# Feature attention in another order, with its statistics taken during the attention before it, and the last unit of a cross attention in another order

**Trace summary.** The page is one execution under the profiler, slowest core; times in us unless marked ns, Lnnn a source line. Parts: engine busy times, 40 slices in busy tenths (PEclk is TensorE's granted clock), DMA queues, the critical chain, the costliest instruction groups (busy, mean ns, idle before and its releaser), DMA issues. The chain is left out here.

```text
span 2503.6 us, 37856 instructions
## 1 busy us (share of the span) xinstructions
PE 2377.6 (95%) x11266; PEld 1758.1 (70%) x11266; DVE 1730.8 (69%) x3723; ACT 1201.9 (48%) x2348; POOL 164.0 (7%) x278
## 2 busy tenths in 40 slices
PE   7899998789999999999998999999999999999788
PEld 6555546667777778655557777777777777777667
DVE  6577877778877664666757666666666666667763
ACT  3477766333333432477754544444444444444631
POOL 0000000100000000000022010001010101010100
PEclk9899999899999999999999999999999999999899
DMA  5622201000000124433302000000000000001001
GB/s 167 194 76 71 71 11 68 1 1 0 0 0 1 55 101 159 150 96 100 89 30 72 1 13 8 13 13 9 12 17 4 17 4 17 4 8 44 1 13 56
DMA packets 71920, 110.47 MB, mean 44 GB/s; under 512 B 14266, under 2 KB 25274, under 8 KB 71194
## 3 DMA queue, kind: packets, MB, share of 16 engines
q1 hardware_dynamic: 71834, 109.38, 14.4%
HBM read 75.26 MB, written 34.08 MB: 44 GB/s over the span
## 5 line engine op out<-in xcount | busy, mean ns | idle before, releaser
L3277 DVE SCALAR_TENSOR_TENSOR x_res<-xa_out_bank,xa_den,x_res 128x512 f32 (+1 forms) x256 | 191.5, 748 | 152.8 <-PE xa_out_bank L2746 152.6
L3123 ACT ACTIVATE xa_pT_hi<-xa_t_bank 128x512 fp32r<-128x512 f32 x256 | 149.6, 597 | 120.7 <-PE xa_t_bank L2945 120.7
L327 DVE TENSOR_REDUCE l1s_mx<-l1s_max_bank 128x1 f32<-128x512 f32 x256 | 156.5, 682 | 68.7 <-PE l1s_max_bank L185 68.7
L2746 PE MATMUL xa_out_bank<-xa_o_w,xa_o_hi 128*128 128x512 f32 x512 | 173.8, 421 | 27.3 <-DVE x_res L3277 25.8
L3134 ACT ACTIVATE xa_prob<-xa_prob,xa_nmax 128x512 f32<-128x512 f32 x256 | 182.7, 716 | 34.0 <-DVE xa_nmax L3244 34.0
L3226 DVE TENSOR_TENSOR xa_pT_lo<-xa_t_bank,xa_pT_hi 128x512 fp32r<-128x512 f32 x256 | 175.8, 687 | 21.8 <-ACT xa_pT_hi L3123 17.8
L327 DVE TENSOR_REDUCE l0s_mx<-l0s_max_bank 128x1 f32<-128x512 f32 x256 | 156.8, 683 | 46.9 <-PE l0s_max_bank L185 46.8
L3244 DVE CUSTOM_DVE_ANT_0 xa_prob<-xa_s_bank,xa_mask_bias 128x512 f32<-128x512 f32 x256 | 171.1, 687 | 21.7 <-PE xa_s_bank L2746 10.0
L1994 DVE SCALAR_TENSOR_TENSOR ffn_yT<-ffn_y,ffn_ysc,ffn_yT 128x512 f32<-128x512 f32 x176 | 129.7, 748 | 46.7 <-PE ffn_y L1740 46.5
L2945 PE MATMUL xa_t_bank<-ident,xa_prob 128*128 128x128 f32 x1024 | 150.8, 275 | 0.0
L2945 PEld LDWEIGHTS xa_t_bank<-ident,xa_prob 128*128 128x128 f32 x1024 | 121.1, 141 | 38.8 <-issue 17.5
(11 more groups left out here) (503 smaller groups left out, 5776.3 us busy)
## 6 DMA issues: line engine op xcount, KB each, us to landing
l0s_q<-l_q SPq DMA_DIRECT2D x96, 128.0 KB, 2.4
l1s_q<-l_q SPq DMA_DIRECT2D x96, 128.0 KB, 3.0
l1s_k<-l_k SPq DMA_DIRECT2D x96, 128.0 KB, 3.2
l0s_k<-l_k SPq DMA_DIRECT2D x96, 64.0 KB, 2.4
x_res<-in_x_dram SPq DMA_DIRECT2D x4, 1024.0 KB, 9.4
l_q<-l_q_hi SPq DMA_DIRECT2D x16, 256.0 KB, 2.6
l_q<-l_q_lo SPq DMA_DIRECT2D x16, 256.0 KB, 3.2
l_q<-l_hi SPq DMA_DIRECT2D x16, 256.0 KB, 2.1
```

The costliest lines, as they stand in the source:

```text
L327: dve.tensor_reduce(self.mx[:, j // QT, j % QT:j % QT + 1], self.max_bank[j % 3][:], AX.X, ALU.max)\
L2746: last = pe.matmul(bank, w, x, start=(m == 0), stop=(m == len(pairs) - 1))
L3123: act.activation(pT_hi[:, kt % (QT - 1), :], t_bank[kt % 2][:], ACT.Copy).then_inc(pT_hi_done, 1)
L3277: dve.scalar_tensor_tensor(xt, out_bank[:], den[:, r, 2, q:q + 1], xt, ALU.mult, ALU.add)\
```

**Timings so far.**

| what | before |
|---|---|
| time, median of 3 runs (us) | 2508.89 (2507.09 to 2509.14) |
| profiled execution (us) | 2505.33 |
| its span (us) | 2503.6 |
| TensorE matmul busy (us, share of span) | 2377.6, 95% |
| VectorE busy | 1730.8, 69% |
| ScalarE busy | 1201.9, 48% |
| mean granted TensorE clock | 0.981 |

**Reference program.**

```python
def _L0_xattn_ref(teacher_logits, teacher_features, Wq, bq, Wk, bk):
    query = jnp.einsum('bnc,dc->bnd', teacher_features, Wq) + bq
    key = jnp.einsum('bnc,dc->bnd', teacher_features, Wk) + bk
    energy = jnp.einsum('bnd,bmd->bnm', query, key)
    attention = jax.nn.softmax(energy, axis=-1)
    return jnp.einsum('bln,bmn->blm', teacher_logits, attention)
...
x = x + _L0_attn_ref(_layernorm(x, axis=-1), ...)
x = x + _L0_xattn_ref(_layernorm(x, axis=-1), ctx_1024, ...)
x = x + _L0_ffn_ref(_layernorm(x, axis=-1), ...)
x = x + _L1_attn_ref(_layernorm(x, axis=-1), ...)
x = x + _L1_xattn_ref(_layernorm(x, axis=-1), ctx_1024, mask_BxS2_bf1, ...)
x = x + _L1_ffn_ref(_layernorm(x, axis=-1), ...)
```

**Patch.** In layer 0, the layer-norm statistics of tiles 0 to 11 are taken in the last pairs of the self attention (before: tiles 0 to 3), with one square root for all of them, and the unpacking of packed weights there starts six pairs earlier; one more round of that attention's loop is written out. In the feature attention the turned features get two sets of buffers (`xT[b % 2]`, the second, `st.fa_xT1`, laid over room of earlier stages), the tiles of the next batch are turned between the mixing products, each mixing step waits only for its own part of the attention, and statistics, unpacking and normalising stand at other places of VectorE's list. In the last cross attention unit the attended outputs, the turns of weights and the turns of tiles 0 to 5 get another order on all three engines, and the turns of tiles 4 and 5 and of one weight group move into the mixture, whose first steps shift likewise. ScalarE's lists change to match.

```diff
-                        st.fa_norm.root(act, 0, batch_tiles(0))
+                        st.fa_norm.root(act, 0, slice(0, 3 * QT))
...
+                    elif last - 10 <= p < last - 4:
+                        for t in range(2):
+                            st.fa_norm.tile_stats(dve, 2 * (p - last + 10) + t)
                     elif p == last - 4:
-                        for t in range(QT):
-                            st.fa_norm.tile_stats(dve, t)
-                    elif p == last - 3:
-                        st.fa_norm.combine(dve, 0, batch_tiles(0))
+                        st.fa_norm.combine(dve, 0, slice(0, 3 * QT))
...
-        xT_hi = sb("fa_xT_hi", [P, KC, S], F32R)
-        xT_lo = sb("fa_xT_lo", [P, KC, S], F32R)
+        warm = sb("fa_warm", [P, 1], F32)
+        xT = [sb(f"fa_xT0_{part}", [P, KC, S], F32R) for part in ("hi", "lo")], st.fa_xT1
...
                 def mix(b, t):
                     if t == 0:
-                        pe.wait_ge(ring.lo_done, at["a", b, QT - 1] + 1)
+                        pe.wait_ge(ring.lo_done, at["x", b, QT - 1] + 1)
                     pe.wait_ge(work_read, out_use(b, t) - 1)
                     tile = slice(t * P, (t + 1) * P)
+                    xT_hi, xT_lo = xT[b % 2]
                     m = 0
                     for k in range(QT):
+                        if t == 0:
+                            pe.wait_ge(ring.lo_done, at["a", b, k] + 1)
                         for x, a in ((xT_hi, attT_hi), (xT_hi, attT_lo), (xT_lo, attT_hi)):
...
                 project_qk(0, 0)
-                turn_x(0, 0)
                 project_qk(0, 1)
-                turn_x(0, 1)
-                turn_x(0, 2)
-                for q in range(QT - 1):
+                for q in range(3):
+                    turn_x(0, q)
+                for q in range(3):
                     energies(0, q)
                 turn_x(0, 3)
-                for n in range(3):
-                    ring.turn(pe, at["w", n])
-                energies(0, QT - 1)
+                energies(0, 3)
+                ring.turn(pe, at["w", 0])
                 for b in range(B):
                     more = b + 1 < B
                     if more:
                         project_qk(b + 1, 0)
                     turn_attention(b, 0)
+                    if b == 0:
+                        ring.turn(pe, at["w", 1])
                     if more:
                         project_qk(b + 1, 1)
-                    turn_attention(b, 1)
-                    turn_attention(b, 2)
+                    if b == 0:
+                        ring.turn(pe, at["w", 2])
+                    for k in range(1, QT):
+                        turn_attention(b, k)
                     if more:
-                        energies(b + 1, 0)
-                    turn_attention(b, 3)
-                    if more:
-                        energies(b + 1, 1)
-                        energies(b + 1, 2)
+                        for q in range(3):
+                            energies(b + 1, q)
                     mix(b, 0)
                     if more:
                         energies(b + 1, 3)
-                    else:
-                        turn_next(0)
-                        turn_next(1)
                     mix(b, 1)
-                    if not more:
-                        turn_next(2)
-                        turn_next(3)
+                    for q in range(2):
+                        turn_x(b + 1, q) if more else turn_next(q)
                     mix(b, 2)
+                    for q in range(2, QT):
+                        turn_x(b + 1, q) if more else turn_next(q)
                     mix(b, 3)
-                    if more:
-                        for q in range(QT):
-                            turn_x(b + 1, q)
...
+                    elif b == 2:
+                        norm.root(act, 0, batch_tiles(3))
+                        pk.norm.root(act, 0, batch_tiles(0))
...
-                        norm.root(act, b, batch_tiles(b + 1))
-                            pk.norm.root(act, 0, batch_tiles(0))
-                        pk.norm.root(act, 1, batch_tiles(1))
...
+                    else:
+                        pk.norm.root(act, 1, batch_tiles(1))
+                        act.wait_ge(ctx_stored, 16 * 2 * B)
+                        for q in range(QT):
+                            ring.take_hi(act, at["f", q])
...
+                def normalise_rows(b, rows):
+                    dve.wait_ge(rden_done, b + 1)
+                    for q in rows:
+                        dve.tensor_scalar(prob[b % 2][:, q, :], prob[b % 2][:, q, :], rden[:, q:q + 1], None, ALU.mult)\
+                            .then_inc(prob_ready, 1)
...
+                norm.scales(dve, 0, slice(0, 3 * QT))
                 normalise(0)
                 take_qk(0, 0)
+                take_qk(0, 1)
                 ring.take_lo(dve, at["x", 0, 0])
-                take_qk(0, 1)
+                for q in range(3):
+                    maximum(0, q)
                 ring.take_lo(dve, at["x", 0, 1])
-                for q in range(QT - 1):
-                    maximum(0, q)
+                maximum(0, 3)
                 ring.take_lo(dve, at["x", 0, 2])
+                invert(0)
+                normalise_rows(0, range(2, QT))
                 ring.take_lo(dve, at["x", 0, 3])
-                for n in range(2):
-                    ring.take_lo(dve, at["w", n])
-                take_down()
-                maximum(0, QT - 1)
-                invert(0)
+                ring.take_lo(dve, at["w", 0])
                 for b in range(B):
                     more = b + 1 < B
+                    if b:
+                        add(b - 1, 3)
+                    if b == 1:
+                        normalise(2)
+                    elif b == 2:
+                        pk.norm.combine(dve, 0, batch_tiles(0))
+                        next_stats(range(4, 6))
                     if more:
                         take_qk(b + 1, 0)
                     ring.take_lo(dve, at["a", b, 0])
+                    if b == 0:
+                        ring.take_lo(dve, at["w", 1])
+                    elif b == 1:
+                        dve.wait_ge(f_ready, 1)
+                        pk.unpack(dve, 2, 0, range(4))
+                    elif b == 2:
+                        dve.wait_ge(scaled, 1)
+                        pk.put_signs(dve)
                     if more:
                         take_qk(b + 1, 1)
+                    if b == 0:
+                        take_down()
                     for k in range(1, QT):
                         ring.take_lo(dve, at["a", b, k])
-                        if b == 1:
-                            if k == 1:
-                                dve.wait_ge(f_ready, 1)
-                            pk.unpack(dve, 2, 0, (2 * k - 2, 2 * k - 1))
                     if more:
                         for q in range(3):
                             maximum(b + 1, q)
-                        add(b, 0)
+                    if b == 0:
+                        last_stats((12,))
+                    elif b == 1:
+                        next_stats((0,))
+                    elif b == 2:
+                        norm.scales(dve, 0)
+                        normalise(3, range(1))
+                    else:
+                        pk.norm.scales(dve, 0)
+                        normalise_next(0)
+                    add(b, 0)
+                    if more:
                         maximum(b + 1, 3)
-                        norm.stats(dve, b, batch_tiles(b + 1))
+                    if b == 0:
+                        normalise(1)
+                    elif b == 1:
+                        pk.unpack(dve, 2, 0, range(4, 8)).then_inc(mag_in, 1)
+                    elif b == 2:
+                        normalise(3, range(1, QT))
+                    else:
+                        pk.norm.scales(dve, 1)
+                        next_stats(range(8, 10))
+                    if more:
                         invert(b + 1)
-                        add(b, 1)
-                        normalise(b + 1)
-                        add(b, 2)
-                        for q in range(2):
-                            ring.take_lo(dve, at["x", b + 1, q])
-                        add(b, 3)
-                        for q in range(2, QT):
-                            ring.take_lo(dve, at["x", b + 1, q])
-                        if b == 0:
-                            pk.column_scales(dve, 1).then_inc(csc_ready, 1)
-                            pk.values(dve).then_inc(f_ready, 1)
-                        elif b == 1:
-                            pk.unpack(dve, 2, 0, (6, 7)).then_inc(mag_in, 1)
-                        elif b == 2:
-                            dve.wait_ge(scaled, 1)
-                            pk.put_signs(dve)
-                        if b:
-                            pk.norm.stats(dve, b - 1, batch_tiles(b - 1))
+                    add(b, 1)
```

(198 more changed lines are left out.)

160 lines of the change are left out of this document (86 added, 74 removed).

**Forecast.** TensorE's list was taken to bound the kernel, busy 95% of the span. The terms -9 - 2.5 - 6 - 2 + 3 sum to -16.5 us, giving 2492 us, with a range of 2482 to 2505 us.

**Outcome.** The edit saved 1.3% of the run time.

The changed kernel took 2475.86 us (median; 2473.14 to 2480.32), the kernel before 2509.01 us beside it: a ratio of 0.9867, with a 95% interval of 0.9852 to 0.9883.

What follows compares the result with a forecast made beforehand.

Steps and rivals of the forecast that it cites:

- the wait of 5.2 us in the last batch: Feature attention: TensorE waits for a low part behind weight signs and four statistics in VectorE's list; 5.2 us.
- 9 us of waits: Feature attention: statistics moved or spread, next batch's tiles turned between mixing products, first turns laid over a wait; 9 of 14.6 us.
- 2.5 us of clock: Feature attention, 460 to 480 us: 5.93 us of matmuls at clock 0.55 would take about 3.3 at full clock; 2.5 us back.
- 8 us in the last unit: Last cross attention unit: 6 us from five waits for residual additions (11.8 us), 2 us from a stretch at clock 0.50.
- a cost of 3 us: VectorE's extra work in layer 0's attention, eight more statistics, and new waits where tiles 4 and 5 come later; 3 us lost.
- three groups of waits: Feature attention: TensorE waits 5.2 us for a low part, 3.2 for normalised probabilities, 6.2 for low parts of queries and keys.
- The rival: Feature attention: VectorE's load, not its list's order, held TensorE up; stated with an experiment (2494 us or less), no chance given.

**Why the prediction was right in direction and half too small.**

**The main cause.** VectorE works through one list in order, and before the change that list had work that TensorE did not need next (weight signs, statistics, unpacking) ahead of the low parts and additions that free its PSUM banks; the change put the lists of the three engines in an order in which they meet. The clearest single proof: with only such work moved behind the low parts (and one square root on ScalarE that depends on it), and VectorE just as busy (88.3 and 87.8 us), the feature attention went from 119.2 to 110.6 us and the kernel took 0.9962 of its time (0.9948 to 0.9976). The whole change brought the stage to 100.0 us. In the last cross attention unit the same reading rests on the trace: no run there separates VectorE's order from the rest of the change.

**Right: the wait of 5.2 us in the last batch.** The prediction laid it to the weight signs and four statistics in VectorE's list. The trace shows 1.75 us of signs, 2.47 us of statistics and their combining between the last tile's low part and the one waited for, and with them moved the wait went.

**The step that failed.** The mechanism held; the sum was mis-sized in four terms. Credited were 9 us of waits and 2.5 us of clock in the feature attention and 8 us in the last unit, less a cost of 3 us: 16.5 us. The traces give 14.0 + 5.2 + 10.6 = 29.8 us and no such cost; the medians differ by 33 us, because the profiled execution of before was 3.7 us faster than its median.

**Too small: the idle time of the feature attention.** The prediction credited 9 us out of 14.6 us in three groups of waits, and left the rest of the stage's waits at nothing. The three went from 14.6 to 5.1 us, 9.5 us less, so that credit was right. But TensorE's idle time in the stage fell by 14.0 us, from 23.2 to 9.2. The missing 4.5 us are mostly two waits that the sum left out: 3.7 us in six waits of the turns for low parts of tiles turned before (0.2 us after), and 1.4 us before the last batch's first mixing product, for a low part (none after).

**Too small: the clock.** The prediction counted one stretch at clock 0.55, 2.5 us. The matmuls of the stage were busy for 96.0 us before and 90.8 after, 5.2 us in all. Two more stretches had run slowly, behind the waits of 3.2 and 3.5 us, where matmuls also started 0.43 us apart (2.7 us at a clock of 0.50 and 3.4 us at 0.57); after the change one such stretch is left behind a wait, of 1.6 us, beside one at the start of the stage that both kernels have. Taken in steps of 2 us, busy time times what the clock lacked of full speed is 8.4 us before and 4.7 after, so an estimated 3.7 of the 5.2 us is the clock; what the rest is stays open. Filling the pauses of the old kernel with idle matmuls, without taking a wait away, gave back 2.8 us behind one pause and 1.9 behind another (the latter no larger than what single executions differ by), and the kernel took 0.9977 of its time (0.9967 to 0.9986): the mechanism was right, its count was one of several.

**Too small: the last unit.** 8 us were credited, 6 of waits and 2 of clock; 10.6 us came in the trace, 7.5 us of idle time and 3.2 us of busy time. The waits for additions fell by 9.8 us and one for the mixture's scores by 1.9, of which longer waits of the turns for low parts took back 4.4 us. The prediction laid the waits to statistics and low parts between the additions. In the longest, 4.6 us, it was mainly the weighing of the mixture's attributes (2.5 us) and two maxima. Alone, this half of the change took 0.9955 of the time (0.9939 to 0.9972), the other half 0.9922 (0.9906 to 0.9939); their product, 0.9877, is within the interval of the whole.

**Wrong: the cost of 3 us.** The prediction charged layer 0's attention for eight more statistics, and new waits at the mixture's start. The first matmul behind layer 0 came on the mean 0.6 us later in four traced kernels with the moved statistics than in four without, less than either group varies, and TensorE's waits for the maxima there were 4.1 us before and 4.3 after. The new waits of the mixture's start are already in the 10.6 us.

**The rival: less work on VectorE.** With only the statistics and the earlier unpacking moved to layer 0, VectorE was busy for 6.8 us less in the stage and the stage was 0.2 us shorter; the kernel was slower, 1.0024 (1.0013 to 1.0036). Moving the statistics did not make the gain by itself; why that kernel was slower is open. Whether the rest of the order would work without that move was not tried.

**What the orders owe each other.** With the new lists of VectorE and ScalarE but the next batch's tiles turned at the end of a batch as before, the stage took 115.3 us. VectorE then sat idle for 6.0 us before a turned tile with residual additions behind it. So of the stage's 19.2 us, 8.6 can be had by delaying statistics, unpacking and signs alone; the other 10.6 us were not split further: they need lists that match, and neither the second set of buffers nor the turns between the mixing products were tried alone.

The Trainium skill, on the page "PSUM — Partial Sum Buffer", section "Engine vs sequencer instructions", calls the queues of ScalarE, VectorE and GpSimd strict FIFO; this trace agrees, with a low part finished 5.2 us after TensorE began to wait for its bank while VectorE worked without a pause on what stood ahead of it. On "TensorE: Matmul & The Clock Gate", Part 1, the Trainium skill gives 426.7 ns between starts of matmuls of 512 columns at the low clock and 215.7 ns at the high one; here they stand 0.43 us apart at a granted clock of 0.50, that is 1.2 GHz, and 0.23 us apart at 1.00, 2.4 GHz, so the low figure agrees and the high one is a little longer in this kernel.

**What to carry to other kernels.**

Where a busy engine waits on another that is never idle, read what stands in that engine's list ahead of the awaited instruction: moving work back that nobody awaits can be worth more than taking work out. List every wait of the stage that the new order touches, the short ones too (six waits of 0.8 us or less made 3.7 us here), and add what the matmuls behind each pause lose at the lower clock. Change the lists of all engines together; one list in the old order cost 15.3 of the 19.2 us gained in this stage.

**What was not expected of the hardware.**

The matmuls behind a pause of 5.2 us and one of 1.4 us ran for 5.29 us at a granted clock of 0.50; with 25 idle matmuls in the two pauses, the same matmuls ran at 1.00. With 50 such matmuls in four pauses of the old kernel, which take no wait away, it took 0.23% less time.
